# x1's rows by VectorE block transposes and DRAM instead of TensorE transposes, with a regrouped order of steps

## The edit

For batches 0 to 6 the M and MX steps are gone. A new step XM turns x1 on VectorE in 32x32 blocks into `stage[0]`; eight DMAs write it to two DRAM arrays in runs of 128 elements, and two DMAs read rows back into `x1_tile`, where BS finds them. So that runs are contiguous, the features of x1 stand in another order, and the host lays out the weights, biases and the residual's source accordingly. Batch 7 keeps M and MX, with a permuted eviction. The order of some other steps moves too: V00 ahead of NP13, and in the last batch and the expert tiles XR0, TP0, TN1, the loads of the last expert, T4 to T13 and the scatters of token lists (RS). The expert outputs have 6 buffers for 4.

```diff
-ROWS, NORMED, PAIR, BIAS, BANK, OUT = 6, 3, 3, 5, 4, 4
+ROWS, NORMED, PAIR, BIAS, BANK, OUT = 6, 3, 3, 5, 4, 6
+RESIDUALS = 4
...
     else:
-        s = steps("""p.XR0 p.XR1 Q00 p.XR2 Q01 p.XR3 Q02 p.NT0 p.M0 p.NT1 Q03 p.NR0 p.MX0
-                     S00 p.NR1 p.LG0 S01 p.M1 S02 PX00 p.LG1 p.MX1 S03 PX01 NP03 PX02
-                     Q10 PX03 p.BS0 p.NT2 p.M2 Q11 p.NR2 p.MX2 p.BS1 p.NT3 Q12 p.M3 p.LG2 p.NR3 p.MX3 Q13 p.LG3 p.LR3""")
-    s += steps("S10") + late(3) + steps("S11 PT00 S12 PX10 S13 PT01 PX11 NP13 PX12")
-    s += steps("V00 PX13 V01 p.BS2 p.BS3 U00 n.CD0") + ...
+        s = steps("""p.XR0 p.XR1 Q00 p.XM0 p.XR2 Q01 p.XM1 p.XR3 p.XM2 Q02 p.XM3 p.NT0 p.NT1 Q03 p.NR0
+                     S00 p.NR1 p.LG0 S01 S02 PX00 p.LG1 S03 PX01 NP03 PX02
+                     Q10 PX03 p.BS0 p.NT2 Q11 p.NR2 p.BS1 p.NT3 Q12 p.LG2 p.NR3 Q13 p.LG3 p.LR3""")
+    s += steps("S10") + late(3) + steps("S11 PT00 S12 PX10 S13 PT01 PX11 V00 NP13 PX12")
+    s += steps("PX13 V01 p.BS2 p.BS3 U00 n.CD0") + ...
...
-    s += steps("GC2") + load(22, 23) + steps("GC3") + load(24, 25) + steps("EL7") + gather(3, 4)
-    s += steps("GS0 TN0") + load(26, 27) + steps("GS1") + load(28, 29)
-    return s + steps("GS2") + load(30, 31) + steps("TP0 GS3")
+    s += steps("GC2") + load(22, 23) + steps("GC3") + load(24, 25, 26, 27) + steps("EL7") + gather(3, 4)
+    s += steps("RP0 GS0 TN0 XR0 GS1 TP0") + load(28, 29, 30, 31)
+    return s + steps("TN1 GS2 GS3")
...
-    names = """GA5 RP0 XR0 XR1 T0 XR2 XR3 T1 M0 M1 MX0 MX1 BS0 T2 M2 M3 MX2 MX3 BS1 T3 LG0 LG1 LG2 LG3 BS2 T4 BS3 LR3
-               T5 RT0 IW0 T6 RK0 T7 TB3 T8 TB4 T9 TB5 T10 TB6 T11 LI0 T12"""
+    names = """GA5 XR1 T0 XR2 XR3 T1 M0 M1 MX0 MX1 BS0 T2 M2 M3 MX2 MX3 BS1 T3 LG0 LG1 LG2 LG3 BS2 BS3 LR3 T4 RT0 IW0
+               T5 RK0 T6 RS0 TB3 T7 RS1 TB4 T8 RS2 T9 RS3 TB5 T10 TB6 T11 T12 LI0 T13"""
...
+        def store_x1(b):
+            def to(dram, r):
+                return dram[bass.ds(b * L, L), r * P:(r + 1) * P].rearrange("(c i) n -> i c n", i=32)
+
+            await_count(sp, waits_passed_sp, x1_done, 4 * b + 4)
+            for r in range(T):
+                turned_rows = stage[0][32 * r:32 * r + 32].rearrange("i (c n) -> i c n", c=blocks)
+                sp.dma_start(to(x1_dram, r), turned_rows).then_inc(x1_stored[r % 2], 16)
+                sp.dma_start(to(x1_early, r), turned_rows).then_inc(x1_copied, 16)
+
+        def load_x1_rows(b, half):
+            if half == 0:
+                for s in range(2):
+                    await_count(sp, waits_passed_sp, x1_stored[s], 32 * b + 32)
+            else:
+                await_count(sp, waits_passed_sp, x1_stats, 4 * b + 2)
+            rows_of_half = x1_dram[bass.ds(b * L + half * (L // 2), L // 2), 0:H]
+            sp.dma_start(x1_tile[:], rows_of_half.rearrange("(t p) h -> p t h", p=P)).then_inc(x1_rows_loaded, 16)
...
             load_next(b + 1)
-            store_x1(b - 1, 0)
-            store_x1(b - 1, 1)
+            store_x1(b - 1)
+            load_x1_rows(b - 1, 0)
             store_probs(b, 0)
-            store_x1(b - 1, 2)
             load_probs(b, 0)
-            store_x1(b - 1, 3)
+            load_x1_rows(b - 1, 1)
             store_probs(b, 1)
...
                 elif kind == "PX":
                     dve.wait_ge(probs_ready, per_dir(b, d, i))
+                    if d == 0 and i == 0 and not here_first:
+                        for s in range(2):
+                            dve.wait_ge(x1_stored[s], 16 * 2 * b)
+                        dve.wait_ge(x1_copied, 16 * T * b)
                     dve.transpose(turned(d, i), probs[:, i].rearrange("p (c j) -> p c j", c=blocks)).then_inc(probs_turned, 1)
...
+                elif kind == "XM":
+                    dve.wait_ge(x1t_done, per_batch(bb, i))
+                    dve.transpose(turned(0, i), x1t_of(bb, i).rearrange("p (c j) -> p c j", c=blocks)).then_inc(x1_done, 1)
                 elif kind == "BS":
                     x1 = x1_of(bb, i)
-                    dve.wait_ge(x1_done, per_batch(bb, i))
+                    if is_last(bb):
+                        dve.wait_ge(x1_done, per_batch(bb, i))
+                    else:
+                        dve.wait_ge(x1_rows_loaded, 16 * per_slot(bb, i))
...
                 if i == 0:
                     pe.wait_ge(experts_ready, 1)
-                    pe.wait_ge(attention.ex_lo, E * C)
...
                 if i + 1 < TILES:
                     transpose_rows(i + 1)
+                if i == 0:
+                    pe.wait_ge(attention.ex_lo, E * C)
```

More of the change, by code:

```diff
@@ L75, in gated_attention_and_experts @@
                                 Wq_s, bq_s, Wk_c, bk_c, bv_c, bg, router_w, router_b,
-                                expert_w, expert_b, x_columns, ctx_columns, Wv_s_columns, Wv_c_columns, Wg_columns, out):
+                                expert_w, expert_b, x_columns, ctx_columns, Wv_s_columns, Wv_c_columns, Wg_columns, x_blocks, out):
     x_rows = x.rearrange("b l h -> (b l) h")
@@ L130, in gated_attention_and_experts @@
         with ExitStack() as scope:
-            attention = attention_part(nc, scope, top, k, x_rows, c_rows, x_columns, ctx_columns, x_stats_dram, x1_dram, x1_early,
+            attention = attention_part(nc, scope, top, k, x_rows, c_rows, x_columns, x_blocks, ctx_columns, x_stats_dram, x1_dram, x1_early,
                                        pt_dram, list_dram, expert_w, (Wv_s_columns, Wv_c_columns, Wg_columns[0:H, :],
@@ L515, in steps_of_a_batch @@
                      CT0 A12 CT1 CT2 A13 CT3 XD0 FOLD2 AH10 AH11 AL10 S00
-                     XD1 AL11 AH12 S01 XD2 AL12 AH13 S02 XD3 AL13 PX00 S03 PX01 NP03 PX02
+                     XD1 AL11 AH12 S01 XD2 AL12 AH13 S02 XD3 AL13 S03 PX00 PX01 NP03 PX02
                      Q10 PX03 CD0 CD1 Q11 CD2 Q12 CD3""") + late(0, 1) + steps("Q13") + late(2)
     else:
-        s = steps("""p.XR0 p.XR1 Q00 p.XR2 Q01 p.XR3 Q02 p.NT0 p.M0 p.NT1 Q03 p.NR0 p.MX0
-                     S00 p.NR1 p.LG0 S01 p.M1 S02 PX00 p.LG1 p.MX1 S03 PX01 NP03 PX02
-                     Q10 PX03 p.BS0 p.NT2 p.M2 Q11 p.NR2 p.MX2 p.BS1 p.NT3 Q12 p.M3 p.LG2 p.NR3 p.MX3 Q13 p.LG3 p.LR3""")
-    s += steps("S10") + late(3) + steps("S11 PT00 S12 PX10 S13 PT01 PX11 NP13 PX12")
-    s += steps("V00 PX13 V01 p.BS2 p.BS3 U00 n.CD0") + late(4, 5) + (steps("SR0") if first else []) + load(0)
+        s = steps("""p.XR0 p.XR1 Q00 p.XM0 p.XR2 Q01 p.XM1 p.XR3 p.XM2 Q02 p.XM3 p.NT0 p.NT1 Q03 p.NR0
+                     S00 p.NR1 p.LG0 S01 S02 PX00 p.LG1 S03 PX01 NP03 PX02
+                     Q10 PX03 p.BS0 p.NT2 Q11 p.NR2 p.BS1 p.NT3 Q12 p.LG2 p.NR3 Q13 p.LG3 p.LR3""")
+    s += steps("S10") + late(3) + steps("S11 PT00 S12 PX10 S13 PT01 PX11 V00 NP13 PX12")
+    s += steps("PX13 V01 p.BS2 p.BS3 U00 n.CD0") + late(4, 5) + (steps("SR0") if first else []) + load(0)
     s += steps("V02 PT02 p.RT0 n.CD1 U01") + late(6, 7) + load(1) + steps("n.XS0 V03 PT03 p.RK0 n.XN0 U02") + late(8, 9)
-    s += load(2, 3) + steps("n.XD0 n.CD2 U03") + late(10) + steps("KC0 KC1 KC2 KC3 n.CD3") + table(0) + steps("V10 PT10")
+    s += load(2, 3) + steps("n.XD0 n.CD2 U03") + late(10) + steps("KC0 KC1 KC2") + steps("n.CD3" if first else "KC3 n.CD3")
+    s += table(0) + steps("V10 PT10 KC3" if first else "V10 PT10")
     s += load(4, 5) + table(1) + steps("CH0 CH1 n.XS1 V11 PT11") + late(11) + load(6) + steps("CH2 CH3 n.XS2") + table(2)
@@ L554, in steps_after @@
 def steps_after():
-    names = """GA5 RP0 XR0 XR1 T0 XR2 XR3 T1 M0 M1 MX0 MX1 BS0 T2 M2 M3 MX2 MX3 BS1 T3 LG0 LG1 LG2 LG3 BS2 T4 BS3 LR3
-               T5 RT0 IW0 T6 RK0 T7 TB3 T8 TB4 T9 TB5 T10 TB6 T11 LI0 T12"""
-    names = names.split() + [f"T{n}" for n in range(13, TILES)] + ["END0"]
+    names = """GA5 XR1 T0 XR2 XR3 T1 M0 M1 MX0 MX1 BS0 T2 M2 M3 MX2 MX3 BS1 T3 LG0 LG1 LG2 LG3 BS2 BS3 LR3 T4 RT0 IW0
+               T5 RK0 T6 RS0 TB3 T7 RS1 TB4 T8 RS2 T9 RS3 TB5 T10 TB6 T11 T12 LI0 T13"""
+    names = names.split() + [f"T{n}" for n in range(14, TILES)] + ["END0"]
     return [(name.rstrip("0123456789"), 0, 0, int(name.lstrip("ABCDEFGHIJKLMNOPQRSTUVWXYZ"))) for name in names]
@@ L571, with attention_part @@
 EXPERT_ORDER = (A_X, A_C, WV_S, CT, XT, WV_C, PAIRS, WG_C)
-def attention_part(nc, scope, top, k, x_rows, c_rows, x_columns, ctx_columns, x_stats_dram, x1_dram, x1_early,
+def attention_part(nc, scope, top, k, x_rows, c_rows, x_columns, x_blocks, ctx_columns, x_stats_dram, x1_dram, x1_early,
                    pt_dram, list_dram, expert_w, late_weights, weights):
@@ L643, in attention_part @@
         sem(n) for n in ("tanh_done", "kept_ready", "nd_ready", "nd_used", "mix_done"))
+    x1_rows_loaded = sem("x1_rows_loaded")
     nt_first, nt_rest, nt_second, nt_third = (sem(n) for n in ("nt_first", "nt_rest", "nt_second", "nt_third"))
@@ L652, in attention_part @@
     in_loaded = [sem(f"in_loaded{i}") for i in range(3)]
-    first_x_loaded = [sem("first_x_loaded0"), sem("first_x_loaded1")]
```

(73 more changed lines are left out.)

## The computation

```python
n = layernorm(x)
Qc, Ks, Vs = n @ Wq_c.T + bq_c, ctx @ Wk_s.T + bk_s, ctx @ Wv_s.T + bv_s
c2s = softmax(Qc @ Ks.T / sqrt(H)) @ Vs
Qs, Kc, Vc = ctx @ Wq_s.T + bq_s, n @ Wk_c.T + bk_c, n @ Wv_c.T + bv_c
s2c = softmax(Qs @ Kc.T / sqrt(H)) @ Vc
gate = sigmoid(concat([c2s, s2c]) @ Wg.T + bg)
x1 = x + tanh(g_xattn) * (gate * c2s + (1 - gate) * s2c)
t = layernorm(x1)
p = softmax(t @ router_w + router_b);  e = argmax(p)
out = x1 + tanh(g_ffn) * max(p) * (t @ expert_w[e] + expert_b[e])
```

## Baseline

| | |
|---|---|
| time, median of 3 runs (lowest to highest) | 1096.76 us (1094.6 to 1097.48) |
| the profiled execution: its own time, its span | 1090.97 us, 1089.2 us |
| TensorE (PE) busy, share of the span | 1070.0 us, 98% |
| VectorE (DVE) busy | 772.2 us, 71% |
| ScalarE (ACT) busy | 444.7 us, 41% |
| GpSimd (POOL) busy | 215.6 us, 20% |
| largest DMA queue (q1), share of 16 engines | 36.3% |
| granted TensorE clock, mean | 0.997 |
| PE share of the chain of waits that ended last | 87% |

### Profiler output for the unedited kernel

One profiled execution on the slowest core, in us unless ns is written; L12 is line 12 of the kernel. 1 busy time (PEld: TensorE's weight loads), 2 busy tenths in 40 slices (PEclk: granted clock), 3 DMA queues, 4 the chain that ended last, 5 costly groups with the idle time before them and its releaser, 6 DMA issues.

```text
span 1089.2 us, 16309 instructions
## 1 busy us (share of the span) xinstructions
PE 1070.0 (98%) x5231; PEld 876.3 (80%) x5231; DVE 772.2 (71%) x1608; ACT 444.7 (41%) x796; POOL 215.6 (20%) x317
## 2 busy tenths in 40 slices
PE   8999999999999999999999999999999999998998
PEld 7877888888888888888888888888888888776886
DVE  6886966776667776676768576857686677966665
ACT  6334533352426242533343343433353346523432
POOL 2000101120113011400140013101220112266664
PEclk9999999999999999999999999999999999998999
DMA  9337404441353224431454045404630555575774
GB/s 309 118 107 230 150 19 136 140 116 39 102 149 102 94 74 129 120 125 39 132 151 125 32 123 167 125 20 135 168 96 20 169 173 150 178 240 168 232 250 125
DMA packets 113902, 143.68 MB, mean 132 GB/s; under 512 B 25435, under 2 KB 58743, under 8 KB 113849
## 3 DMA queue, kind: packets, MB, share of 16 engines
q1 hardware_dynamic: 103680, 117.24, 36.3%
q0 software_dynamic: 7264, 19.20, 5.5%
q10 hardware_dynamic: 2904, 6.63, 1.8%
HBM read 98.94 MB, written 45.93 MB: 133 GB/s over the span
## 4 chain that ended last, share of the span: by engine, by line
PE 87%; DVE 7%; issue 2%; ACT 2%; DMA 1%; POOL 0%; SPq 0%; ACTq 0%; POOLq 0%; DVEq 0%
PE mm L165 56%; PE u L1111 15%; PE u L165 10%; PE mm L1952 2%; DVE arena L1353 2%; PE tr L165 2%; PE tr L1071 1%; DVE pairs_as_f L1384 1%; DVE mx L1372 1%; ACT probs L1225 1%; PE tr L1165 1%; DMA token_lists<-x_tile 1%; DMA pairs_as_f<-in_x 1%; ACT arena L1233 0%; DVE probs L1348 0%
## 5 line engine op out<-in xcount | busy, mean ns | idle before, releaser
L165 PE MATMUL mm<-arena 128*128 128x512 f32 x1512 | 359.8, 391 | 2.0 <-DVE arena L1353 1.6
L165 PEld LDWEIGHTS mm<-arena 128*128 128x128 f32 x1512 | 281.7, 188 | 61.5 <-DVE arena L1353 1.8
L1111 PE MATMUL u<-arena 128*128 128x512 f32 x768 | 183.6, 391 | 2.8 <-DVE arena L1353 2.7
L165 PE MATMUL mm<-arena,q_pair 128*128 128x512 f32 x768 | 184.0, 394 | 0.0
L1111 PEld LDWEIGHTS u<-arena 128*128 128x128 f32 x768 | 142.9, 188 | 35.7 <-issue 5.4
L165 PEld LDWEIGHTS mm<-arena,q_pair 128*128 128x128 f32 x768 | 142.0, 188 | 29.3 <-issue 0.5
L1568 POOL TENSOR_SCALAR stats<-stats 128x1 f32<-128x1 f32 x28 | 11.7, 419 | 555.4 <-DVE stats L1482 554.8
L1225 ACT ACTIVATE probs<-mm,neg_top 128x512 f32<-128x512 f32 x64 | 44.2, 690 | 136.6 <-DVE neg_top L1376 136.6
L1218 ACT ACTIVATE arena<-mm 128x512 fp32r<-128x512 f32 x64 | 38.2, 598 | 137.9 <-PE mm L165 122.6
L1353 DVE TENSOR_TENSOR arena<-mm,arena 128x512 fp32r<-128x512 f32 x65 | 44.4, 684 | 70.5 <-ACT arena L1218 44.8
L165 PE MATMUL mm<-c2s_pair,arena 128*128 128x512 f32 x360 | 86.3, 389 | 0.0
(11 more groups left out here) (262 smaller groups left out, 1451.2 us busy)
## 6 DMA issues: line engine op xcount, KB each, us to landing
slot_as_f<-in_x_by_columns SPq DMA_DIRECT2D x14, 1024.0 KB, 7.2
slot_as_f<-in_ctx_by_columns SPq DMA_DIRECT2D x8, 1024.0 KB
probs_by_keys<-slot_as_f SPq DMA_DIRECT2D x32, 256.0 KB, 4.0
pairs_as_f<-probs_by_keys SPq DMA_DIRECT2D x8, 1024.0 KB, 6.1
probs_by_keys<-pairs_as_f SPq DMA_DIRECT2D x32, 256.0 KB, 4.5
probs<-probs_by_keys SPq DMA_DIRECT2D x8, 1024.0 KB, 5.3
in_tile<-in_ctx SPq DMA_DIRECT2D x31, 256.0 KB
x_rows<-x_tile SPq DMA_DIRECT2D x29, 256.0 KB
```

The costliest lines, as they stand in the source:

```text
L165: last = pe.matmul(bank, lhsT(a, c), rhs(b, c), start=start and n == 0, stop=stop and n == C * len(PASSES) - 1)
L1111: last = pe.matmul(u_bank[m][:], v_pair[:, i % 2, a, tile(m)], pt_pair[:, i % 2, p], start=i == 0 and n == 0, stop=i == T - 1 and n == 2)
```

## Forecast, written ahead of the run

TensorE, busy for 98% of the span, was taken to set the pace. From 1096.8 us, minus 12.2 (transposes), 4 (expert tiles) and 1 (earlier V00), plus 3.5 (stall), gives 1083 us, range 1073 to 1092 us.

## Measured

Faster: a run takes 1.7% less time than it did.

The changed kernel took 1078.32 us (median; 1075.04 to 1081.13) against 1097.12 us for the kernel before, measured beside it. The ratio is 0.9833, with a 95% interval of 0.9806 to 0.9859: 15.5 to 21.3 us faster. The profiled execution took 1075.04 us with a span of 1073.3 us, 15.9 us less than the span before, at the same mean granted clock of 0.997.

The account below looks back on a forecast made before the run.

Parts of the forecast that it names:

- The bound: Whole kernel: TensorE, busy 98% of the span, sets the pace; taking 112 of 140 transposes off it saves 12.2 us.
- The stall: First turning of probabilities on VectorE waits for x1's 512-byte stores; TensorE loses 0.5 us a batch, 3.5 us in all.
- VectorE's added work: Query products: four block transposes a batch, 0.71 us each, 2.8 us, fit barely into 3.9 us of VectorE idle time.
- The order of steps in the batches: Batches: evicting the first value block (V00) earlier gives 1 us back.
- The expert tiles: Expert tiles: reordering gives back 4 us of TensorE's 5.27 us idle stretch, where router work and list scatters preceded a gather.
- The other side: x1's stores at 130 GB/s: VectorE stalls some 5 us every batch, time about 1104 us; chance of slower 0.05.

## Looking back

### Why the prediction was right, and where it was wrong

**The bound.** The prediction held that TensorE sets the pace, 98% busy, so that work taken off it counts in full. That was right and is the main cause of the result: 16 transposes of 128x128 left TensorE in each of seven batches. With the new order of steps but the transposes still on TensorE, a batch takes 112.94 us. With the new order and without the transposes it takes 111.07 us, if half of x1's short stores are taken away so that they hold nothing up. That is 1.87 us a batch, 13.1 us in seven. The prediction had 12.2 us, from the transposes' share of the chain of waits.

**The stall.** The prediction had eight stores of 256 KB in 512-byte runs ending some 12 us after their start, the first turning of probabilities on VectorE waiting for them, the row maximum behind it 1 to 2 us late, and TensorE losing 0.5 us a batch. Its 12 us were 10.2 us of transfer and 1.8 us for which it gave no reason; from the first store's issue to VectorE's start the trace has 12.4 us. It also has stores at some 205 GB/s and a wait of 1.75 us (11.0 us over seven batches), and the run with half the short stores gained 0.53 us a batch. The row maximum started 0.9 us later than in that run, counted from the first matmul behind the scores (1.09 us, against 0.20): it slipped less than forecast, and less of the slip was absorbed. The mechanism was right, and so was the size of what TensorE lost: 3.7 us in all. The places at which TensorE stands were not named. In the batch followed, 0.41 us are lost in the query products behind the scores, whose weight loads wait 0.54 us for the exponential that follows the late row maximum, and 0.29 us ahead of the router's products, which wait for a split of x1 that VectorE reaches late. With three copies of x1 stored, TensorE waits 5.62 us for that exponential in one batch.

**VectorE's added work.** Four block transposes of 0.70 us were said to fit, barely, into 3.9 us of idle time during the query products. They did; with the short stores halved TensorE lost nothing there.

**The order of steps in the batches.** Evicting the first value block earlier was put at 1 us in all. Here the term was mis-sized: the kernel before with only the order of steps changed lost 0.53 us from each batch, 3.7 us in seven, and its last gate started 4.0 us earlier. In the batch followed, a wait of 0.30 us ahead of the attended sums is gone. From the value products ahead of it to the products behind it is 8.75 us with the old order (421.57 to 430.32 us) and 8.18 us with the new one (420.33 to 428.51 us), so the whole gain lies in this place. With the old order put back into the changed kernel the wait returns, at 0.32 us.

**The opening and batch 0.** The prediction had no term for them. By the gate of batch 0, before any x1 is turned, the changed kernel is 1.2 us ahead. Some 0.4 us of this come from the first value block and some 0.4 us from the query products behind batch 0's first scores, where the first turning of probabilities moved behind the last of these scores.

**The expert tiles.** This step failed. The prediction expected 4 us back from an idle stretch of TensorE of 5.27 us, ahead of which router work and list scatters stood before a gather. From the last batch's gate to the last tiles the kernel before took 158.9 us and the changed kernel 157.3: 1.6 us came back. Summed over windows of one microsecond, TensorE stood idle for 8.4 us of this part before and for 6.0 us after. An estimate from the same windows (busy time, times the share of the clock that was not granted) is that the lower clock cost 2.7 us before and 3.4 us after.

The idle stretch became two waits of 1.82 us and one of 0.89 us, 4.5 us together. The scatters were spread over four tiles and not removed. GpSimd spends about 1.3 us on each indirect DMA with its issue (1.00 + 0.30), so a tile with a gather, an output scatter and a list scatter takes 3.9 us, more than TensorE's 3.2 us a tile. That the scatters cause these waits is a reading of the traces; no run took the scatters out. The clock fell behind these waits as it had fallen behind the one long wait, and also once more, behind the narrow matmuls; this second fall is in every profile except that of the kernel before, with either order.

What the new order is worth in the tiles stays open. With the transposes on TensorE it made this part 2.1 us longer (158.9 to 160.9 us). With x1 turned by VectorE the part took 162.0 us in the old order and 157.3 us in the new one, 4.7 us less, of which 3.1 us are the estimated difference in lost clock. These are single executions. The two kernels with fewer and more stores, both in the new order, took 159.7 and 160.1 us.

**The sum.** 1083 us was forecast and 1078.32 us measured. In the profiled executions the gain is 15.9 us where the forecast had 13.7: the transposes gave 13.1 us (forecast 12.2), the stall took 3.7 (3.5), the order in the batches gave 3.7 (1), the opening and batch 0 gave 1.2 (nothing), and the tiles gave 1.6 (4). That the total came so near is in part luck, as the 2.4 us missing from the tiles and 3.9 us of unforeseen gains have opposite signs. The medians differ by 18.8 us. What separates 15.9 from 18.8 lies inside the interval of the ratio (15.5 to 21.3 us) and is not explained further.

**The other side.** The strongest way to a slower kernel was stores at 130 GB/s. They did not run so slowly, but the danger was real: with a third copy of x1 stored, VectorE waited 7.3 us a batch and the kernel took 1131.63 us, in one run.

### What to carry to other kernels

Where one engine is busy for 98% of the span, price a change by the instructions it takes off that engine, and then look for the first wait at which the new path can come late. Here VectorE's wait of 1.75 us cost 0.53 us a batch, and its wait of 7.3 us cost 7.8 us, 2.2 of them through a lower clock (118.89 us a batch, against 111.07 us with no such wait). A wait on a store that frees a buffer belongs in that search as much as a wait on data; halving the short stores ahead of it brought the last gate 3.6 us forward. Do not count an idle stretch as gained because what stands ahead of it is spread out: here 5.27 us of waiting became 4.5 us in three pieces.

### What the runs showed of the hardware

Stores in runs of 512 bytes moved some 205 GB/s with the DMA engines over 90% busy (199 to 208 in the full slices, one at 242); stores of the same rows in 2 KB runs, in the kernel before, moved 367 and 388 GB/s. The Trainium skill, in "DMA: Bandwidth & Descriptors", section Specifications, names 512 bytes as the least transfer for line rate; for these stores the measurement differs, and it decides: they got little more than half of what the 2 KB runs got. Each of the short stores also reads 32 partitions of SBUF where the long ones read 128, and no run parts the two, so that the length of the run alone does this is not shown.

TensorE's clock fell during an idle stretch of 5.62 us (granted 1.00 from 408 to 413 us and 0.55 from 413 to 418 us, with TensorE idle from 410.15 to 415.77 us; then 24 matmuls took 7.84 us for 5.60). It rose again under these matmuls: 0.77 from 418 to 423 us, and the 48 that start at 426.95 us took 11.16 us, full pace. The Trainium skill, in "TensorE: Matmul & The Clock Gate", section "What's actually happening", says that the throttled state is the default and that activity lifts it; this trace agrees. The idle wait in that batch therefore cost 40% more than its own length: 5.6 us idle and 2.2 us slow.

The clock also fell while TensorE was shown busy. In the changed kernel 32 matmuls of 8 columns ran for 3.5 us from 943.83 us on, the granted clock from 945 to 950 us was 0.76, and the twelve expert matmuls behind them took 4.52 us for 3.00. The same 32 matmuls in the kernel before left the clock at 1.00, so it does not happen every time.
